# Order of work in a fused state-space scan: batch 0's inputs ahead of the softplus, and the last chunk of each batch

**Profiler page.** One profiled execution on the slowest core, in us unless ns is written; L12 is line 12 of the kernel. 1 busy time (PEld: TensorE's weight loads), 2 busy tenths in 40 slices (PEclk: granted clock), 3 DMA queues, 4 the chain that ended last, 5 costly groups with the idle time before them and its releaser, 6 DMA issues. The chain is left out here.

```text
span 810.2 us, 10784 instructions; the slowest of 8 cores (804.0 to 810.2 us)
## 1 busy us (share of the span) xinstructions
PE 637.5 (79%) x3585; PEld 379.0 (47%) x3585; DVE 536.9 (66%) x1478; ACT 355.9 (44%) x590; POOL 221.9 (27%) x289
## 2 busy tenths in 40 slices
PE   0899686999999996999798787998495525577975
PEld 0786373444444443687686452222253312343443
DVE  4566854888878888443596668882676767557623
ACT  1354436766657663333454332267231243132551
POOL 0300222454455553354652151000011302200000
PEclk9999857999999997999899795699697656578998
DMA  8200000000000000000300000100000000002000
GB/s 256 72 1 1 0 27 1 1 2 1 1 1 1 2 1 2 1 1 1 104 1 1 1 1 29 41 1 1 1 1 0 1 0 0 0 8 63 2 1 14
DMA packets 5727, 13.06 MB, mean 16 GB/s; under 512 B 1352, under 2 KB 4264, under 8 KB 5288
## 3 DMA queue, kind: packets, MB, share of 16 engines
q1 hardware_dynamic: 5240, 9.38, 3.7%
q10 hardware_dynamic: 432, 2.99, 1.4%
HBM read 9.25 MB, written 0.26 MB: 12 GB/s over the span
## 5 line engine op out<-in xcount | busy, mean ns | idle before, releaser
L1623 DVE TENSOR_REDUCE a_mx<-PS 128x1 f32<-128x512 f32 (+3 forms) x128 | 67.8, 583 | 20.3 <-PE PS L1453 12.2
L1563 ACT ACTIVATE a_Pb<-PS 128x1024 f32<-128x1024 f32 (+3 forms) x64 | 52.9, 866 | 58.9 <-PE PS L1488 30.2
L1874 PE MATMUL PS<-XT,W 128*128 128x512 f32 (+1 forms) x112 | 63.6, 682 | 0.0
L458 ACT ACTIVATE r_gates<-PS,W 128x256 f32<-128x256 f32 x96 | 41.0, 475 | 46.1 <-PE PS L415 43.9
L409 PE MATMUL PS<-XT,W 128*128 128x256 f32 x192 | 49.4, 395 | 1.3 <-DMA own_slot<-own 1.3
L1451 PE MATMUL PS<-Ks,Qs 128*128 128x512 bf16 (+3 forms) x128 | 46.1, 410 | 4.5 <-DVE a_mx L1623 1.9
L415 PE MATMUL PS<-r_c,W 128*128 128x256 f32 x192 | 47.5, 384 | 0.0
L2212 DVE SCALAR_TENSOR_TENSOR XN<-XN,ms_bct 128x1024 f32<-128x1024 f32 x32 | 41.3, 1291 | 3.6
L409 PEld LDWEIGHTS PS<-XT,W 128*128 128x128 f32 x192 | 37.9, 199 | 7.3 <-DMA own_slot<-own 1.7
L1486 PE MATMUL PS<-Qs,Ks 128*128 128x512 bf16 (+3 forms) x128 | 36.3, 362 | 5.7 <-DMA Qs<-a_mT 5.4
L2025 ACT ACTIVATE XN<-PS 128x1024 f32<-128x1024 f32 x32 | 33.0, 1031 | 15.7 <-PE PS L1905 15.6
(11 more groups left out here) (405 smaller groups left out, 1576.4 us busy)
## 6 DMA issues: line engine op xcount, KB each, us to landing
W<-w ACTq DMA_DIRECT2D x1, 1900.0 KB, 17.6
W<-w SPq DMA_DIRECT2D x1, 1900.0 KB, 21.7
WE<-e SPq DMA_DIRECT2D x1, 1536.0 KB, 8.0
X<-x SPq DMA_DIRECT2D x2, 512.0 KB, 8.6
X<-x ACTq DMA_DIRECT2D x2, 512.0 KB, 9.1
Qs<-a_qparts SPq DMA_DIRECT2D x12, 80.0 KB
Ks<-a_kparts SPq DMA_DIRECT2D x12, 80.0 KB
r_w_raw<-q SPq DMA_DIRECT2D x1, 560.0 KB, 7.6
```

Source lines behind the costliest of these rows:

```text
L458: act.activation(gates[:, h_, k, :], banks[3 * h_ + k][:, 0:HALF], fn, bias=w(b)).then_inc(gate_ready, 1)
L1563: act.activation(Pb[:, kt % 2, 2 * pair:2 * pair + 2, q0:N], PS[:, 2 * pair:2 * pair + 2, q0:N], ACT.Exp).then_inc(exped, 1)
L1623: take(kind, n, lambda bank: dve.tensor_reduce(mx[:, g % 2, qt * JH + j:qt * JH + j + 1], bank[:, 0:cols], AX_X, ALU.max))
L1874: pe.matmul(banks[6 + (7 * v + k) % 2][0:rows, :], env["W"][:, a:a + rows], XT[:, bass.ds(b * N, N)], start=True, stop=True).then_inc(p1_f ...
```

**Starting point.**

| | before |
|---|---|
| time, median of 3 runs | 813.54 us (810.19 to 814.17) |
| the profiled execution's own time | 812.03 us |
| its span, slowest core (cores 804.0 to 810.2) | 810.2 us |
| DVE, PE, ACT, POOL busy, whole span | 536.9, 637.5, 355.9, 221.9 us |
| from 104 to 143 us: PE, DVE, ACT busy, PE clock | 29.18, 18.04, 19.29 us, 0.69 |
| from 162 to 186.5 us (24.5 us): PE, DVE, ACT busy, PE clock | 23.16, 21.08, 15.74 us, 1.00 |

**Reference program.**

```python
dt = jax.nn.softplus(zxbcdt[..., -NHEADS:] + dt_bias)
xBC = silu(causal_conv(xBC, conv_w, taps=4) + conv_b)   # x (256), B (16), C (16)
def step(h, inp):
    dA = exp(dt_t * A)
    h = dA * h + dt_t * x_t[..., None] * B_t
    y_t = einsum('bhpn,bn->bhp', h, C_t) + D_param * x_t
...
mlp_skip = silu(z0) * x0
return concatenate([mlp_skip, gate * layernorm(y)]) @ W_out.T
```

**Modification.** Ahead of batch 0: projections 2, 3 and 4 are issued between the turns of the rows (behind groups 3, 4 and 6), 5 and 6 behind the last rate products; ACT's first taps and SiLUs for batch 0 stand ahead of the softplus. Batch 0's items get banks of their own. In every pass: the half of x whose taps Pool adds is the first one (item 1, SPREAD), and DVE adds the taps of the second; DVE's last tap (2,3) moves from chunk 2 to chunk 3, behind the addition into Y (finish). ACT takes the exponential of the next batch's first chunk behind the SiLUs and the copy of xt. DVE forms the gated mlp ahead of mixing the next batch's first chunk. The rows of the selection matrix are loaded to another part of the spare buffer.

```diff
-        sel32 = spare[:, 0:MH * P]
+        sel32 = spare[:, 2 * MH * P:3 * MH * P]
-        TAPPED = [((0, 1), (0, 2), (0, 3)), ((1, 1), (1, 2)), ((1, 3),), ()]
+        SPREAD = 1
+        TAPPED = [((0, 1), (0, 2), (0, 3)), ((2, 1), (2, 2)), (), ((2, 3),)]
+        EARLY_ROWS = {3: 2, 4: 3, 6: 4}
+        def bank_of(b, k):
+            if b == 0:
+                return banks[(6, 5, 7, 4, 6, 7, 6)[k]]
+            return banks[6 + (7 * (b % 2) + k) % 2]
@@ PE, turned_rows
+                    if g in EARLY_ROWS:
+                        project(0, 0, EARLY_ROWS[g])
                 for g in range(G - FIRST_ROWS, G):
                     mm = raw_rates(g)
                 mm.then_inc(raw, 1)
+                project(0, 0, 5)
+                project(0, 0, 6)
@@ PE, one
-                    if proj and (scan or c):
+                    if proj and scan:
                         for k in PROJECTED[c]:
                             project(b + 1, v, k)
                 if proj:
                     chunk_front(b + 1, v, 0)
-                    project(b + 1, v, 5)
-                    project(b + 1, v, 6)
+                    if scan:
+                        project(b + 1, v, 5)
+                        project(b + 1, v, 6)
@@ ACT, rates (in the loop over the groups g, and behind it)
+                    if g == 4:
+                        first_tap(0, 0, 2)
+                    if g == 5:
+                        small_inputs(0)
+                wide_input(0, 0)
+                wide_input(0, 1)
+                gates(0)
                 act.wait_ge(steps, 3)
@@ ACT, one (small_inputs, wide_input and gates hold the SiLUs that stood here)
-                    if scan and c < TPG - 1 or proj and c == TPG - 1:
+                    if scan and c < TPG - 1:
                         chunk_decay(ci)
...
                 if proj:
+                    if not scan:
+                        chunk_decay(0)
...
+                        small_inputs(n)
+                        wide_input(n, 0)
+                        wide_input(n, 1)
+                        gates(n)
                     chunk_inputs(n * 4)
+                    if scan:
+                        chunk_decay(n * 4)
@@ POOL
-                pool.tensor_tensor(acc[:, 1, j:N], acc[:, 1, j:N], shifted[j - 1][:, 0:N - j], ALU.add).then_inc(pool_taps, 1)
+                pool.tensor_tensor(acc[:, 0, j:N], acc[:, 0, j:N], shifted[j - 1][:, 0:N - j], ALU.add).then_inc(pool_taps, 1)
-                        for j in ((), (1,), (2, 3), ())[c]:
+                        for j in ((), (1, 2), (3,), ())[c]:
                             later_tap(b + 1, j)
@@ DVE, one (gated holds the two products that stood behind mix)
                     if scan and last >= 0:
                         finish(last)
+                    if proj and scan and c == TPG - 1:
+                        for k, j in TAPPED[c]:
+                            other_tap(b + 1, v, k, j)
                     if scan:
                         advance(b, c)
                         skip(b, u, c)
...
-                    if proj and scan:
+                    if proj and scan and c < TPG - 1:
                         for k, j in TAPPED[c]:
                             other_tap(b + 1, v, k, j)
                 if proj:
                     n = b + 1
+                    gated(n)
                     mix(n, 0)
```

More of the change, by code:

```diff
@@ L1737, in mamba_scan @@
         spare = env["XN"][:, :, :].rearrange("p t d -> p (t d)")
-        sel32 = spare[:, 0:MH * P]
-        shifted = [sel32[:, 0:N], sel32[:, N:2 * N], sb("shifted", [P, N])[:, :]]
+        sel32 = spare[:, 2 * MH * P:3 * MH * P]
+        shifted = [spare[:, 0:N], spare[:, N:2 * N], sb("shifted", [P, N])[:, :]]
         Eb = spare[:, MH * P:3 * MH * P].rearrange("p (u h t) -> p u h t", u=2, h=MH)
@@ L1808, in _ @@
         def _(sp):
-            sp.wait_ge(x_turned, G)
+            sp.wait_ge(x_turned, 6)
             sp.dma_start(sel32[:, :], env["s_in"]).then_inc(slanded, 16)
@@ L1845, in cumulative_sums @@
                 pe.matmul(banks[1][:, 0:NT * MH], w("tri"), flat(ra), start=True, stop=True).then_inc(cum_sums, 1)
+                pe.wait_ge(p1_act, 4)
                 pe.matmul(banks[4][:, 0:NT * MH], w("ones"), flat(ra), start=True, stop=True).then_inc(cum_sums, 1)
@@ L1867, in project @@
                 name, m, rows = ITEMS[k]
-                if k < 4:
-                    if b or k >= 2:
-                        pe.wait_ge(p1_dve, b * 4 - 1 + k)
+                if b == 0:
+                    if k in (4, 5):
+                        pe.wait_ge(p1_dve, k - 3)
+                    elif k == 6:
+                        pe.wait_ge(p1_act, 5)
+                elif k < 3:
+                    pe.wait_ge(p1_dve, b * 4 - 1 + k)
+                elif k == 3:
+                    pe.wait_ge(p1_act, b * 5 + SPREAD + 1)
+                elif k == 4:
+                    pe.wait_ge(p1_dve, b * 4 + 2)
                 else:
@@ L1873, in project @@
                 a = WL[name][0] + m * P
-                pe.matmul(banks[6 + (7 * v + k) % 2][0:rows, :], env["W"][:, a:a + rows], XT[:, bass.ds(b * N, N)],
+                pe.matmul(bank_of(b, k)[0:rows, :], env["W"][:, a:a + rows], XT[:, bass.ds(b * N, N)],
                           start=True, stop=True).then_inc(p1_full, 1)
@@ L1982, in decays @@
                 act.activation(ry, rt, ACT.Exp).then_inc(act_done, 1)
-                act.wait_ge(prep, 2)
             def copy_sums():
@@ L1998, in first_tap @@
                 tap = lambda j: w("convw", rows)[:, i * DCONV + 3 - j:i * DCONV + 4 - j]
-                bank = banks[6 + (7 * v + k) % 2][0:rows, :]
+                bank = bank_of(b, k)[0:rows, :]
                 if b:
@@ L2003, in first_tap @@
                 first = act.activation(acc[0:rows, i, :], bank, ACT.Identity, bias=w("convb", rows)[:, i:i + 1], scale=tap(0))
-                if k < 2:
+                if k != SPREAD:
                     first.then_inc(p1_act, 1)
@@ L2009, in first_tap, with small_inputs, wide_input, gates @@
                     last.then_inc(p1_act, 1)
+            def small_inputs(n):
+                act.wait_ge(taps, n * 6 + 3)
+                act.activation(BT[:, n % 2, :], acc[0:16, 2, :], ACT.Silu).then_inc(conv_ready, 1)
+                act.activation(CT[:, n % 2, :], acc[32:48, 2, :], ACT.Silu).then_inc(conv_ready, 1)
+            def wide_input(n, m):
+                if m == 0:
+                    act.wait_ge(pool_taps, n * 3 + 3)
+                else:
+                    act.wait_ge(taps, n * 6 + 6)
+                act.activation(xc[:, n % 2, m, :], acc[:, m, :], ACT.Silu).then_inc(conv_ready, 1)
+            def gates(n):
+                for m in range(2):
+                    k = 3 + m
+                    act.wait_ge(p1_full, n * 7 + k + 1)
+                    if n:
+                        act.wait_ge(mlp_ready, n * 2 + m - 1)
+                    act.activation(sz[:, m, :], bank_of(n, k), ACT.Silu).then_inc(p1_act, 1)
             def chunk_inputs(ci):
@@ L2035, in one @@
                         chunk_inputs(ci)
-                    if scan and c < TPG - 1 or proj and c == TPG - 1:
+                    if scan and c < TPG - 1:
                         chunk_decay(ci)
-                    if proj and c < 2 and (scan or c):
+                    if proj and scan and c < 2:
                         for k in PROJECTED[c]:
@@ L2086, in later_tap @@
             def later_tap(n, j):
-                pool.wait_ge(p1_act, n * 5 + 3)
+                pool.wait_ge(p1_act, n * 5 + SPREAD + 1)
                 if j > 1:
                     pool.wait_ge(pool_taps, n * 3 + j - 1)
-                pool.tensor_tensor(acc[:, 1, j:N], acc[:, 1, j:N], shifted[j - 1][:, 0:N - j], ALU.add).then_inc(pool_taps, 1)
+                pool.tensor_tensor(acc[:, 0, j:N], acc[:, 0, j:N], shifted[j - 1][:, 0:N - j], ALU.add).then_inc(pool_taps, 1)
             def rates():
@@ L2138, in rates @@
                 dve.memset(cs, 0.0).then_inc(cs_cleared, 1)
-                for k, j in TAPPED[0] + TAPPED[1] + TAPPED[2]:
+                for k, j in TAPPED[0] + TAPPED[1] + TAPPED[3]:
                     other_tap(0, 0, k, j)
@@ L2184, in other_tap @@
                 i = (k - 1) % 3
-                bank = banks[6 + (7 * v + k) % 2]
+                bank = bank_of(b, k)
                 if j == 1:
@@ L2188, in other_tap @@
                 else:
-                    dve.wait_ge(taps, b * 6 + 3 * k + j - 1)
+                    dve.wait_ge(taps, b * 6 + 3 * (k // 2) + j - 1)
                 dve.scalar_tensor_tensor(acc[0:rows, i, j:N], bank[0:rows, 0:N - j],
@@ L2193, in other_tap @@
                 if j == DCONV - 1:
-                    dve.wait_ge(taps, b * 6 + 3 * k + 3)
+                    dve.wait_ge(taps, b * 6 + 3 * (k // 2) + 3)
                     dve.sem_inc(p1_dve, 1)
@@ L2259, in measure, with gated @@
                     dve.bn_aggr(row(YMV, first + i), st[:, i, :])
```

(8 more changed lines are left out.)

**Forecast.** Work order and one chain were taken to bound the scan ahead of batch 0, DVE's nearly full period the boundaries after. 813.5 less 3.6 ahead of batch 0 and 2.4 at seven boundaries gave 807.5 us, range 802 to 812.5.

**Outcome.** The edit hardly moved the run time (-0.27%).

The changed kernel took 812.13 us (median of 20 runs, 810.00 to 813.18) against 813.9 us before (20 runs): ratio 0.9973, 95% interval 0.9963 to 0.9982, that is 0.27% or about 2 us less. The profiled execution took 811.67 us, its span was 809.9 us on core 6 (810.2 us before, on core 3).

A forecast was written before the change was run, and what follows sets the result against it.

The forecast's parts named there:

- DVE's own work is unchanged and nearly fills the period.: At the seven batch boundaries: DVE idles only 1.13 us before the next bct, so at most that can go.
- 0.35 us a boundary: At seven batch boundaries: PE's last products come about 0.9 us sooner, less new waits; 2.4 us in all.
- 8.0 us won: Ahead of batch 0: transposes directly follow the cumT copies, 4.9 us, and most of projections 5 and 6 goes, 3.1.
- 4.4 paid for three projections: Ahead of the rate products, where PE has no gap: three added projections cost 2.9 to 5.8 us, taken as 4.4.
- The way to end slower: Mixing behind projection 5 and gatings costs 5.6 us, front gains only 2: 817 us; slower by over 0.5% had chance 0.10.

**Why the prediction came out too low.**

The measured time is 812.13 us where 807.5 was forecast: of the 6.0 us of the forecast about 2 came. **The main cause of the outcome is that Pool's three adds per batch now overlap DVE's mixings and hold them up: the 32 mixings took 53.6 us in place of 41.3. A batch period at full PE clock rose by this from 22.51 to 23.96 us. In sum the seven periods took 8.0 us more on the slowest core, and that ate the 7.8 us that the new order ahead of batch 0 had won there.** With Pool's adds cut to 64 columns, and nothing else changed, the period fell to 22.26 us, and the seven periods took 155.6 us in the mean of the cores, against 167.5 with the whole adds and 159.4 before. The ratio to the kernel before was 0.9873 in that run, and 0.9973 for the change itself in another series of runs. What was left of the gain is in the metric alone: in the profiled executions the slowest core's span fell from 810.2 to 809.9 us, and the mean of the eight cores rose from 807.2 to 808.2.

- *"DVE's own work is unchanged and nearly fills the period."* This step failed. The list of DVE's instructions is unchanged, but their durations are not: its busy time in a period rose from 19.65 to 21.33 us. The prediction priced the moves of the tap, the gating and the exponential, and left Pool's new part out of the sum. The shifted copies now come from chunk 0, so Pool starts its taps at once behind its work for chunk 2, at 167.00 us in batch 1, where the mixing starts at 167.04. The mixing then took 2.30 us: its own 1.23 and about the 1.08 of one tap. Before, Pool waited for ACT until that mixing was over, and it took 1.23. The mixing of chunk 3, beside the third tap, took 1.98 us in place of 1.46. The Trainium skill, page "SBUF — State Buffer", section "SBUF: two separate sides", states that VectorE and GpSimd share a pair of ports as an exclusive lock, held for a whole instruction, and that a VectorE instruction with two SBUF inputs competes for it with a GpSimd instruction that reads SBUF. The trace agrees: the mixing reads two tensors in SBUF, and it was held up by 1.07 us, about as long as the tap; beside taps of 64 columns the same mixing took 1.35 us.
- *Moving the addition into Y ahead of the last tap, and gating and exponential to new places, gives 0.35 us a boundary.* Near in size with Pool's taps done early: from that addition to the next batch's first state copy it is 8.81 us after (174.70 to 183.51) and 8.12 before (180.69 to 188.81), and 0.94 of the 8.81 is the tap and its gap, which used to stand ahead. That leaves a gain of 0.25 us, as does the period of 22.26 us with the short adds against 22.51 before. It is not right for the boundary order by itself: with the new boundary order but Pool's taps at their old place the period was 23.11 us, as the gating then hung on Pool's last tap.
- *Ahead of batch 0: 8.0 us won, 4.4 paid for three projections, net 3.6.* The run that had only this part gained 3.5 us (interval 0.9 to 6.1), but the agreement is luck, as both terms missed. On the slowest cores of the two traces the way from the last copy of the cumulative sums to the first state fell from 11.92 to 5.05 us, 6.87 won. Of this 1.67 went again between the softplus and that copy, a cost that the prediction did not have: the turns of the sums took 3.65 us at a granted clock of 0.50 in place of 1.99 at 1.00; a projection that had kept PE busy ahead of them had moved away, and PE now stood idle 3.24 us ahead of them in place of 1.54. That leaves 5.2 us for 8.0. The price of the projections came out at minus 2.6 us on these two cores: the softplus began 20.80 us into the scan in place of 23.43, as PE stood at 1.2 GHz in that stretch before and at 2.4 GHz after. This is no general gain. On the four cores before that had stood at 2.4 GHz for all or nearly all of that stretch, the softplus began 17.2 to 18.0 us in; against these the projections cost 1.3 to 3.6 us. In the mean of the cores the softplus began 0.7 us later, and the whole part ahead of batch 0 is 6.4 us shorter. The forecast read one core, the slowest, whose 8.30 us of waiting for the softplus were 2.6 to 3.0 us on those four.
- *The way to end slower: gating first delays each boundary by 0.8 us.* It did not happen so in the change: the gating waits 0.55 us for projection 5, and DVE idles 2.63 us in a period after and 2.86 before. The loss came from elsewhere, out of the busy time. With Pool's taps back at their old place it did happen: the gating waited 1.28 us, and the period was 0.60 us longer than with the old boundary order.

What stays open: by the periods and the part ahead of batch 0, the change should stand about 5 us behind the kernel with the new order ahead of batch 0 alone (167.5 against 160.9 us in seven periods, 39.4 against 40.8 ahead of them); by the ratios it is 1.3 us (0.9973 against 0.9957), with intervals that allow up to 4.6 us. The two were timed in different series of runs, beside a kernel before of 813.9 and of 816.11 us. Why the PE clock falls in some boundaries of the old order and in none of the new was not isolated either; seen was only that PE waited 1.94 us ahead of such a fall.

**What to carry to other kernels.**

An instruction list that stays the same on the bottleneck engine is not work that stays the same: when a change moves GpSimd's instructions in time, look at which VectorE instructions they will now run beside, and price those with two SBUF inputs as if the two engines took turns, as here (2.30 us for 1.23 and 1.08). A helper that used to wait may have been harmless just because it waited. And the costs of two parts that look independent (where Pool's taps stand, the order at the boundary) need not add up. Against a period of 22.51 us with neither, Pool's new part alone cost 1.60 us, the new boundary order alone 0.60, and both together 1.45; with the collision taken away, both together gained 0.25. Last, a row of the slowest core need not hold for the others: look at the same stretch on all cores before taking it as the cost of the code.

**What the runs showed of the hardware.**

- VectorE and GpSimd took turns in both directions: the mixing that began at 167.04 us, beside the first of two adds of Pool, took 2.30 us in place of 1.23, and the second of these adds took 1.89 us where one alone takes 1.08.
- VectorE instructions that read one operand from PSUM and one from SBUF were not slowed: DVE's two taps that began at 169.26 us beside Pool's second add took 1.52 us, and 1.53 before without it.
- PE busy without a gap on the same small products stood at a granted clock of 0.50 on one core (core 3 before, 110 to 113 us) and of 1.00 on another (core 5). With 512-column projections between them the clock was 1.00 from 105 to 113.5 us on all eight cores in the traces of all five kernels that have them. That the projections keep it up fits this; it was not tested by itself.
